# Two layers of an FFN interleaved across rows, with the next row's input prepared earlier

**Trace summary.** The page is one execution under the profiler, slowest core; times in us unless marked ns, Lnnn a source line. Parts: engine busy times, 40 slices in busy tenths (PEclk is TensorE's granted clock), DMA queues, the critical chain, the costliest instruction groups (busy, mean ns, idle before and its releaser), DMA issues.

```text
span 1529.6 us, 28299 instructions
## 1 busy us (share of the span) xinstructions
PE 1307.2 (85%) x9810; PEld 636.3 (42%) x9810; DVE 948.7 (62%) x1717; ACT 813.9 (53%) x1108; POOL 486.9 (32%) x728
## 2 busy tenths in 40 slices
PE   3446669899898998989888998989888998989999
PEld 1122324444444444444444444444434444444454
DVE  6545666766747676675756677575656667574352
ACT  1235465655636565564736565564646556474531
POOL 4144342424314242432424242331414243242210
PEclk8666779999999999999999999999999999999999
DMA  3110303021121302112120302212030211211110
GB/s 106 57 58 15 114 15 115 15 87 49 50 87 36 108 22 98 33 50 94 42 95 28 112 19 71 66 43 94 30 115 20 83 49 50 80 43 45 55 37 14
DMA packets 69268, 91.87 MB, mean 60 GB/s; under 512 B 11181, under 2 KB 40461, under 8 KB 69133
## 3 DMA queue, kind: packets, MB, share of 16 engines
q1 hardware_dynamic: 69132, 90.04, 17.8%
HBM read 36.97 MB, written 25.69 MB: 41 GB/s over the span
## 4 chain that ended last, share of the span: by engine, by line
PE 58%; DVE 16%; issue 13%; ACT 10%; DMA 1%; POOL 1%; SPq 1%; DVEq 1%; ACTq 0%; POOLq 0%
PE psC L1067 24%; PE psV L1020 8%; PE psA L927 6%; PE psA L945 5%; ACT probs L489 4%; PE psC L1079 4%; PE psV L1036 4%; DVE rm_diag L743 3%; PE psB L1002 3%; PE psA L937 2%; DVE rm_off L736 2%; ACT y L470 2%; DVE rm_off L734 2%; DVE rm_off L733 2%; PE psC L1048 1%
## 5 line engine op out<-in xcount | busy, mean ns | idle before, releaser
L489 ACT ACTIVATE probs<-psB,exp_scale 128x1024 f32<-128x1024 f32 x320 | 355.7, 1112 | 200.7 <-PE psB L1002 199.5
L1067 PE MATMUL psC<-h1h,w 128*128 128x512 f16 x1024 | 390.6, 381 | 20.1 <-DVE h1l L790 10.2
L1067 PE MATMUL psC<-h1l,w 128*128 128x512 f16 x1024 | 388.7, 380 | 0.0
L411 POOL TENSOR_SCALAR_AFFINE_SELECT probs<-probs 128x256 f32<-128x256 f32 (+1 forms) x448 | 193.8, 447 | 418.4 <-ACT probs L489 418.4
L419 POOL TENSOR_SCALAR_AFFINE_SELECT diag<-diag 128x1024 f32<-128x1024 f32 x128 | 140.8, 1100 | 501.9 <-ACT diag L497 501.9
L497 ACT ACTIVATE diag<-psA 128x1024 f32<-128x1024 f32 x128 | 131.3, 1026 | 177.5 <-PE psA L945 159.2
L733 DVE TENSOR_REDUCE rm_off<-psA 128x2 f32<-128x768 f32 x128 | 122.3, 956 | 160.2 <-PE psA L945 160.2
L790 DVE SCALAR_TENSOR_TENSOR h2l<-psC,h2h 128x512 f16<-128x512 f32 x128 | 88.0, 687 | 194.1 <-ACT h2h L522 178.9
L945 PE MATMUL psA<-kS,qS 64*128 64x128 f16 (+2 forms) x1792 | 134.1, 255 | 84.0 <-DVE rm_off L734 35.9
L1067 PEld LDWEIGHTS psC<-h1h,w 128*128 128x128 f16 x1024 | 99.9, 98 | 159.3 <-issue 51.3
L522 ACT ACTIVATE h2h<-psC 128x512 f16<-128x512 f32 x128 | 76.3, 596 | 160.7 <-PE psC L1067 160.7
(11 more groups left out here) (135 smaller groups left out, 1773.2 us busy)
## 6 DMA issues: line engine op xcount, KB each, us to landing
outs<-osum SPq DMA_DIRECT2D x64, 256.0 KB, 2.1
x_in<-in_L_attn_x SPq DMA_DIRECT2D x16, 512.0 KB, 8.2
qS<-qkh SPq DMA_DIRECT2D x32, 256.0 KB
kS<-qkh SPq DMA_DIRECT2D x32, 256.0 KB, 2.4
x<-in_L_attn_x SPq DMA_DIRECT2D x16, 512.0 KB, 3.8
att<-outs SPq DMA_DIRECT2D x32, 256.0 KB
rsum<-recips SPq DMA_DIRECT2D x32, 256.0 KB
out<-x SPq DMA_DIRECT2D x32, 256.0 KB, 2.2
```

Source lines behind the costliest of these rows:

```text
L411: last = pool.affine_select(out=d, in_=d, compare_op=ALU.is_ge, fill=0.0, base=0, pattern=[[0, d.shape[1]], [1, P]], channel_multiplier=-1)
L489: act.activation(probs[:, slot(par, u), :, :], psB[:, :, :], ACT.Exp, scale=exp_scale[:, 0:1]).then_inc(s_exp, 1)
L1067: last = pe.matmul(c_bank(w), weights[:, k, m * P:(m + 1) * P], act_in[part][:, k, :], start=(k == 0 and part == 0), stop=(k == k_last and ...
```

**Old kernel.**

- time, median of 3 runs (lowest to highest): 1527.33 us (1524.67 to 1531.36)
- time of the profiled execution, and its span: 1531.3 us, 1529.6 us
- TensorE (PE) busy: 1307.2 us, 85% of the span
- VectorE (DVE), ScalarE (ACT), GpSimd (POOL) busy: 948.7, 813.9, 486.9 us
- chain of work that ended last: PE 58%, DVE 16%, issue 13%, ACT 10%
- FFN eviction, high part (ACT, L522): mean of one 596 ns
- FFN eviction, low part (DVE, L790): mean of one 686 to 687 ns

**Task.**

```python
x = x + attention(layernorm(x))         # 16 heads of 16, causal softmax, output projection,
                                        # then a layernorm of its own with gamma and beta
x = x + ffn(layernorm(x))

def ffn(x):                             # weights are +1 or -1, given as booleans
    h = concatenate([x, -x], axis=-1)
    h = relu(s0 * (h @ sign(k0))) * 2   # first layer,  512 -> 1024
    h = relu(s1 * (h @ sign(k1))) * 2   # second layer, 1024 -> 1024
    return s2 * (h @ sign(k2))          # third layer,  1024 -> 256
```

**Patch.** The first layer of row `c` and the third layer of row `cr` (the row ahead, whose second layer has just ended) alternate in steps 62 to 93, by the string `MIX`; the second layer runs from step 94 to step 61 of the next iteration. The first layer uses banks 0 and 2 of `psC` in turn, the third layer bank 1 alone, for one half of the row after the other; the transposes of z use banks 2 and 0. The statistics and the normalization of the next row's x move from steps 58 to 74 to steps 10 to 24; the first projection to queries runs 5 steps after the transposes of x (2 before), and the steps of the other projections, the stacking DMAs, and the layernorms shift by 1 to 4 steps. The residual copy of x is loaded for row `c` at step 6 (before: for row `b` at step 68), and GpSimd adds beta to it in four quarters at steps 18, 22, 26 and 30 (before: in one operation at step 84). Cut to its core:

```diff
-        STEPS, FFN_AT = 96, 62
+        STEPS, MIX_AT = 96, 62
+        MIX = "11113311331133113311113333113333"
+        L2_AT = MIX_AT + len(MIX)
         UNIT_AT = [5 + u * 15 // 4 for u in range(NS)]
         PV_AT = [UNIT_AT[5 * g + 6] if 5 * g + 6 < NS else 82 for g in range(NG)]
-        DIVIDE_AT, PROJECT_AT = (14, 15), (18, 21)
-        Y_STATS_AT, Y_MEAN_AT, Y_NORM_AT = (21, 22, 25, 26), 31, 32
-        X1_AT, X1_STATS_AT, X1_MEAN_AT, Z_NORM_AT, Z_AT = (36, 38, 40, 42), (37, 39, 41, 43), 49, 50, 55
-        X_STATS_AT, X_MEAN_AT, X_NORM_AT = (58, 60, 62, 64), 70, 71
-        FINISH_AT = (FFN_AT - 8, FFN_AT)
-        X_AT, QK_AT, V_AT, MAX_AT = 80, (82, 83, 85, 87), (90, 92), 86
-        L1, L2 = KC * KF, KC * KF + KF * KF
+        X_STATS_AT, X_MEAN_AT, X_NORM_AT = (10, 11, 12, 13), 17, (18, 20, 22, 24)
+        DIVIDE_AT, PROJECT_AT = (15, 16), (19, 22)
+        Y_STATS_AT, Y_MEAN_AT, Y_NORM_AT = (22, 23, 25, 26), 32, (33, 34, 35, 36)
+        X1_AT, X1_STATS_AT, X1_MEAN_AT = (37, 39, 41, 43), (38, 40, 42, 44), 50
+        Z_NORM_AT, Z_AT, FINISH_AT = (51, 52, 53, 54), 56, (MIX_AT + 18, MIX_AT + 32)
+        X_AT, QK_AT, V_AT, MAX_AT = 80, (85, 86, 88, 90), (92, 94), 86
 
         def piece_at(step):
 
-            return (False, STEPS - FFN_AT + step) if step < FFN_AT else (True, step - FFN_AT)
+
+            if step < MIX_AT:
+                return False, 2, step + STEPS - L2_AT
+            if step < L2_AT:
+                layer = MIX[step - MIX_AT]
+                return layer == "1", int(layer), MIX[:step - MIX_AT].count(layer)
+            return True, 2, step - L2_AT
 
         def ends(step):
 
-            first, f = piece_at(step)
-            if f < L1:
-                return (first, f // KC) if f % KC == KC - 1 else (first, None)
-            if f < L2:
-                return (first, KF + (f - L1) // KF) if (f - L1) % KF == KF - 1 else (first, None)
+            first, layer, f = piece_at(step)
+            if layer == 1 and f % KC == KC - 1:
+                return first, f // KC
+            if layer == 2 and f % KF == KF - 1:
+                return first, KF + f // KF
             return first, None
 
         def c_bank(w):
-            return psC[:, w % 3, :]
+            return psC[:, (0, 2)[w % 2] if w < KF else (w - KF) % 3, :]
+
+        def z_bank(k):
+            return psC[:, (2, 0)[k], :]
+
+        def out_bank():
+            return psC[:, 1, :]
 
...
-                    if b is not None and step == FINISH_AT[1] + 6:
-                        if past(b, 1):
-                            sp.wait_ge(s_out, 32 * (b - 1))
-                        sp.dma_start(x1[1 - par][:, :, :], xv[b]).then_inc(s_res, 16)
-                    if an is not None and step == 86:
+                    if c is not None and step == 6:
+                        if past(c, 1):
+                            sp.wait_ge(s_out, 32 * (c - 1))
+                        sp.dma_start(x1[par][:, :, :], xv[c]).then_inc(s_res, 16)
+                    if an is not None and step == 87:
                         stack(an, 1 - par, 0)
                     if a is not None and step == 88:
                         shift(a, par)
                     if b is not None and step == 89:
                         recips_out(b, 1 - par)
-                    if an is not None and step == 90:
+                    if an is not None and step == 91:
                         stack(an, 1 - par, 1)
...
-                    if b is not None and step == 84:
-                        pool.wait_ge(s_res, 16 * (b + 1))
-                        pool.tensor_tensor(x1[1 - par][:, :, :], x1[1 - par][:, :, :],
-                                           beta_r[:, None, :].to_broadcast([P, NT, C]), ALU.add).then_inc(s_xb, 1)
+                    for n in range(NT):
+                        if c is not None and step == 18 + 4 * n:
+                            if n == 0:
+                                pool.wait_ge(s_res, 16 * (c + 1))
+                            pool.tensor_tensor(x1[par][:, n, :], x1[par][:, n, :], beta_r, ALU.add).then_inc(s_xb, 1)
...
             def z_transposed(c):
                 pe.wait_ge(ln2.s_out, NT * (c + 1))
                 for k in range(KC):
-                    if past(c) and k == 0:
-                        pe.wait_ge(s_cl, 2 * KF * c)
-                    if past(c) and k == 1:
-                        pe.wait_ge(s_fin, 2 * c - 1)
+                    if past(c):
+                        pe.wait_ge(s_cl, 2 * KF * c + k - 2)
                     for n in range(NT):
-                        last = pe.transpose(c_bank(k)[:, n * P:(n + 1) * P], y[:, n, k * P:(k + 1) * P], ident[:, :])
+                        last = pe.transpose(z_bank(k)[:, n * P:(n + 1) * P], y[:, n, k * P:(k + 1) * P], ident[:, :])
                     last.then_inc(s_z, 1)
 
-            def ffn_piece(c, f):
-                first = f < L1
-                w, k = divmod(f, KC) if first else (KF + (f - L1) // KF, (f - L1) % KF)
-                weights, act_in, k_last = (w0, zT, KC - 1) if first else (w1, h1, KF - 1)
-                if k == 0:
-                    if w == 0:
-                        pe.wait_ge(s_zl, 2 * c + 2)
-                    elif w == 2:
-                        if past(c):
-                            pe.wait_ge(s_fin, 2 * c)
-                    elif w > 2:
-                        pe.wait_ge(s_cl, 2 * KF * c + w - 2)
-                if w == KF:
-                    pe.wait_ge(s_cl, 2 * KF * c + k + 1)
-                m = w % KF
+            def ffn_first(c, f):
+                w, k = divmod(f, KC)
+                if w == 0 and k == 0:
+                    pe.wait_ge(s_zl, 2 * c + 2)
+                elif w >= 2 and k == 0:
+                    pe.wait_ge(s_cl, 2 * KF * c + w - 1)
                 for part in range(2):
-                    last = pe.matmul(c_bank(w), weights[:, k, m * P:(m + 1) * P], act_in[part][:, k, :],
-                                     start=(k == 0 and part == 0), stop=(k == k_last and part == 1))
-                if k == k_last:
+                    last = pe.matmul(c_bank(w), w0[:, k, w * P:(w + 1) * P], zT[part][:, k, :],
+                                     start=(k == 0 and part == 0), stop=(k == KC - 1 and part == 1))
+                if k == KC - 1:
                     last.then_inc(s_c, 1)
 
-            def ffn_out(c, f):
+            def ffn_second(c, f):
+                m, k = divmod(f, KF)
+                if m == 0:
+
+                    pe.wait_ge(s_cl, 2 * KF * c + max(k + 1, KF - 1 if k == 0 else 0))
+                elif m == 1 and k == 0:
+                    if past(c):
+                        pe.wait_ge(s_fin, 2 * c)
+                elif m > 2 and k == 0:
+                    pe.wait_ge(s_cl, 2 * KF * c + KF + m - 2)
+                for part in range(2):
+                    last = pe.matmul(c_bank(KF + m), w1[:, k, m * P:(m + 1) * P], h1[part][:, k, :],
+                                     start=(k == 0 and part == 0), stop=(k == KF - 1 and part == 1))
+                if k == KF - 1:
+                    last.then_inc(s_c, 1)
+
+            def ffn_third(c, f):
                 t, q = f // 4, f % 4
-                if t == 0:
-                    pe.wait_ge(s_cl, 2 * KF * c + (2 * KF if q == 3 else 2 * KF - 2))
-                o = c_bank(2 * KF + t // 2)[:, (t % 2) * C:(t % 2 + 1) * C]
+                if f == 0:
+                    pe.wait_ge(s_cl, 2 * KF * (c + 1))
+                elif f == 8:
+                    pe.wait_ge(s_fin, 2 * c + 1)
                 for k in (2 * q, 2 * q + 1):
                     for part in range(2):
-                        last = pe.matmul(o, h2[part][:, k, t * P:(t + 1) * P], w2[:, k, :],
-                                         start=(k == 0 and part == 0), stop=(k == KF - 1 and part == 1))
+                        last = pe.matmul(out_bank()[:, (t % 2) * C:(t % 2 + 1) * C], h2[part][:, k, t * P:(t + 1) * P],
+                                         w2[:, k, :], start=(k == 0 and part == 0), stop=(k == KF - 1 and part == 1))
                 if t % 2 and q == 3:
```

More of the change, by code:

```diff
@@ L437, in iteration @@
                     for n in range(NT):
-                        if c is not None and step == Y_NORM_AT + 1 + n:
+                        if c is not None and step == Y_NORM_AT[n] + 1:
                             y_gamma(c, n)
@@ L516, in z_high @@
                 act.wait_ge(s_z, 2 * c + k + 1)
-                act.activation(zT[0][:, k, :], c_bank(k), ACT.Copy).then_inc(s_zh, 1)
+                act.activation(zT[0][:, k, :], z_bank(k), ACT.Copy).then_inc(s_zh, 1)
             def ffn_high(c, w):
@@ L546, in iteration @@
                     for n in range(NT):
-                        if c is not None and step == Y_NORM_AT + n:
+                        if c is not None and step == Y_NORM_AT[n]:
                             norm_apply(lny, c, y, y, n)
-                        if c is not None and step == Z_NORM_AT + n:
```

(13 more changed lines are left out.)

**Effect.** Run time went down by 0.9%.

| | before | after |
|---|---|---|
| median time (runs) | 1527.12 us (5) | 1513.94 us (5) |
| ratio, with its 95% interval | | 0.991 (0.9891 to 0.9929) |
| span of the profiled run | 1529.6 us | 1512.2 us |

The change makes the kernel 0.9% faster by 13 us, where the forecast had 32 us. The profiled runs differ by 17.4 us, since that of before was the slowest of its five runs; what follows splits these 17.4 us.

The account below looks back on a forecast made before the run. TensorE, busy 78.13 of 85.4 us a row, was taken to bound the kernel; 2.3 us a row over some 15 rows, 35 us, less 3 us at the end, gave 1495 us, between 1466 and 1530 us.

Parts of the forecast that it names:

- the stage: 15 us with the first layer alone, ScalarE and VectorE full: evictions about half as often, 2.7 us of TensorE's idle time winnable.
- Gain of a steady row: Steady state, TensorE idle time: 2.3 us a row expected, of at most 7.3 us that can be won.
- the four statistics: VectorE's statistics of x, 4 x 413 ns, were to leave the full 15 us for steps 10 to 24.
- Number of rows that gain: Over the whole run, some 15 rows were to gain 2.3 us each.
- The sum: Whole kernel: 2.3 us a row over some 15 rows, 35 us, less 3 us at the end: 1495 us.
- Cost at the end: At the very end, about 3 us lost in all; the work of TensorE was to stay as it is.
- two stalls at the end: Third layer waits once for the last eviction and once for its only output bank, about 3 us in all.
- The earlier x: Normalizations and statistics leave for steps 10 to 24; with fewer evictions, 3 to 4 us of 15 off each full engine.
- The wait for x: x lands about when step 10 comes; VectorE may wait 1 to 3 us at its statistics, mostly hidden from TensorE.
- The feared slower kernel: Late x at step 10 blocks VectorE; TensorE loses 3 us a row beyond the mix's win: about 1540 us.
- Idle time at the transposes of z: Idle time elsewhere in the row, above all at the transposes of z, should stay.

**Why the prediction was right about the stage and wrong in its sum.**

**The main cause of the gain: the evictions of the first FFN layer were spread over twice as many steps, out of a stage in which ScalarE and VectorE were full.** In the kernel before, TensorE ran the first layer in steps 62 to 77. In the last 15 us ahead of the projection to queries those two engines were busy 4.85 to 5.00 of every 5 us, except for ScalarE at its end, and in ten steady rows (from row 4's maxima of the scores to row 14's) TensorE waited 16.4 us for the evictions of x, 13.4 us for those of the first layer and 6.5 us for those of the second. In the changed kernel none of these waits is left in TensorE's list of waits, which goes down to 3.6 us, and ten rows take 852.53 us in place of 879.05. With the alternation alone, and x prepared where it was before, ten rows take 852.69 us: the alternation, with the shift of the steps and of the residual's load that came with it, makes the whole of it. The alternation of layers as such is not needed for that: the kernel before with its FFN 16 steps later, the layers still one after another, so that the third layer, which has no evictions, fills steps 62 to 77, takes 832.28 us for ten rows and 0.9651 of the time (0.9605 to 0.9697, two runs). That kernel also loses the wait of the transposes of z, 16.6 us in ten rows before and 17.2 us in the changed kernel, so its lead over the change is not one of evictions alone.

The Trainium skill, "Perfetto Trace Analysis", section "Optimization Strategy", says that a kernel whose most-contended engine changes over time may gain by interleaving its regimes. The trace agrees, with 26.4 us in ten rows for the alternation alone, but the plain delay won 46.8 us there.

**Gain of a steady row: the number came out, in part by luck.** 2.3 us a row had been forecast from 2.7 us of idle time of TensorE in the 15 us in which, as the forecast has it, the first layer runs alone; 2.65 us were measured on average. But the three waits for evictions that left the list had come to 36.3 us in ten rows, more than forecast, and 18.3 us came back as waits of the output projection for the bias addition (14.1 us) and the division (4.2 us), which the forecast did not have. And the average is of two kinds of iteration. Those within a turn of the loop, like the one that the forecast was read from, went from 86.13 to 84.43 us on average and gained 1.7 us. Those across the end of a turn went from 89.68 to 86.08 and gained 3.6 us: in ten rows, 9.4 of the 26.5 us are a smaller loss at the turns of the loop. The forecast knew of no such loss, and why it shrank was not tested. The stage was also read roughly: the first layer's matmuls began at 924.75 us and the second layer's at 938.41, so that 1.2 of the 2.7 us, the wait ahead of the projection for the evictions of x, came behind the first layer; and the four statistics counted as relief of these 15 us, 930 to 945, had run at 923.1 to 926.0.

**Number of rows that gain: wrong.** The sum counted some 15 rows and 35 us; all rows together brought 27.5 us. The ten rows gained 26.5 us and rows 2 to 4 another 3.7 (172.6 us before, 169.0 after). But up to row 2 the changed kernel took 2.4 us longer (254.71 against 252.32 us), and the stretch from row 14 to 15 lost 0.3 us. So some 12 rows gained. In the first 200 us before, TensorE is busy 103.87 us at a mean granted clock of 0.70. Why the start took longer stays open; with x put back alone row 2 came at 253.26 us, with the division and the projection one step earlier at 250.54. The forecast had also taken 85.4 us for a row from one iteration; the ten rows before took 87.9 us each, since iterations of 86.1 us and of 88.5 to 91.1 us take turns.

**Cost at the end: wrong.** The forecast said that TensorE's work stays as it is and charged about 3 us for two stalls at the end. The work is the same in total, but with the first layer of a row spread over the third layer of the row ahead, the second and the third layer of every row come at least 16 pieces later, and the last row's come when nothing else is left. From the last row's maxima to the end the kernel takes 157.32 us in place of 147.20: 7.1 us more of TensorE's work (148.76 against 141.62 us busy) and 3.0 us more idle time. The two stalls were sized about rightly: there TensorE waits 1.4 us for the last eviction and 0.8 us for its only output bank. The 7 us of work had been left out. Every kernel with the alternation in it has such an end (157.3 us with x back in its old place), and the one with x alone has not (147.22 us). The delayed FFN without alternation pays for the work too (148.23 us busy), but not for the stalls, and takes 152.01 us.

So the profiled runs' 17.4 us are 1.3 at the start, 26.5 in ten rows, less 0.3 and less 10.1 us. Against the sum, 35 less 3 us, the rows fell 7.5 us short and the end cost 7.1 us more. By the medians the gain is 13.2 us; the further 4.2 us that the profiled pair differs by are a difference between runs.

**The earlier x brings nothing on top.** It had been counted on for a good part of the relief, 3 to 4 us of 15 from each full engine together with the evictions. Alone it wins 11.8 us in ten rows and 0.55% of the time, and all of that in the iterations across the end of a loop turn; on top of the alternation the ten rows stay as they are (852.69 without, 852.53 with it), and the ratios, 0.9887 (0.9846 to 0.9929) without and 0.991 (0.9891 to 0.9929) with it, cannot be told apart. Its price lies in steps 10 to 24. With the alternation alone the output projection on TensorE waits 9.3 us for the bias addition in ten rows; with the earlier x it is 14.1 us, and 4.2 us more for the division. Before the change neither was in its list.

**The wait for x: foreseen; that it is hidden is not shown.** VectorE waits 10.5 us in ten rows for x to land, 1.05 us a row, the lower end of the 1 to 3 us that were forecast. The forecast held it to be mostly hidden from TensorE. But the chain of work that ended last now has the load of x in it with 6% of the span, and one stretch of it leads from the landing over VectorE's statistics, division, reductions and bias addition to the output projection. With x loaded ahead of the attention's outputs the wait was gone, and ten rows took 854.38 us, no less than 852.53; but there the division waited 6.6 us for its own loads in its place. With the statistics 7 steps later it was gone too, but a wait for GpSimd, 40.7 us in ten rows, came in its place, so that run says nothing about it. The feared slower kernel, with the score reductions held up, did not come: TensorE's waits for them are 13.3 us in ten rows before and after.

**What the forecast did not see: one step.** The change also put the division and the projection one step later, so that VectorE's bias addition stands in the same step as, and behind, a row-maximum reduction of 1.22 us. With these two put one step back alone, the wait for the bias addition fell from 14.1 to 7.3 us, that for the division went from 4.2 to 5.0 us, and the time fell to 0.9802 of before (0.9766 to 0.9839), where the whole change has 0.991. Its profiled run (1505.07 us, where the median is 1500.03) is 8.9 us shorter than that of the change: 3.5 us of it in the ten rows, 4.5 us at the start. That the step costs time is shown; by which waits beyond the 3.5 us stays open.

**Idle time at the transposes of z stays:** right, 16.6 us in ten rows before and 17.2 us after.

**What to carry to other kernels.**

In a pipeline over rows, look first for the stage in which the eviction engines are full, and move work without evictions into it; shifting a whole chain of layers by a stage can do that with few constants, and did more here than interleaving two layers (832.28 against 852.69 us for ten rows). Before counting a gain per row, take the length of a row from several iterations, count the rows that are bound by what is removed, and charge the end of the program with the TensorE work that comes later. Where engines run fixed lists in order, a shift by one step can put a short instruction that another engine waits for behind a long one.

**What the runs showed of the hardware that was not expected.**

The steady iterations come in two lengths. The loop holds two iterations, and where one turn of it ends TensorE stood still for reasons that the profile does not name ("issue"): in ten rows before, 9.8 us in ten pieces, the longest 2.1 us. The same stage in two successive iterations before, first across the end of a turn, then within one:

```profile
957.32:962.32 5.00, 3.95 (x22) 1.89 (x21) 1.45 (x3) 0.60 (x1) 0.00 (x0) 1.00 0.45 139
871.19:876.19 5.00, 5.00 (x35) 2.37 (x34) 1.45 (x3) 0.63 (x2) 0.00 (x0) 1.00 0.50 155
```

TensorE was busy 3.95 of 5 us in the one and 5.00 us in the other. The clock adds to it. In two of the five iterations across a turn before, the mean granted clock was 0.98, and TensorE was busy 80.60 and 80.70 us for the 613 matmuls that took 79.10 to 79.16 us in the other three. In the first of the two it had been idle for 2.14 us in one piece when the granted clock fell to 0.50, which is the lower of its levels, 1.2 of 2.4 GHz:

```profile
440.00:442.00 2.00, 0.52 (x2) 0.25 (x3) 2.00 (x3) 0.00 (x0) 0.09 (x1) 0.84 0.06 16
442.00:444.00 2.00, 2.00 (x14) 0.74 (x14) 0.91 (x2) 0.05 (x1) 0.00 (x0) 0.50 0.00 0
```

In the changed kernel each of the ten iterations has 1.00.

So TensorE's busy time is no count of its work: the ten rows hold the same matmuls in every kernel (6121 to 6123 in the records), and it was 792.83 us before, 789.78 us after and 785.06 us with the FFN 16 steps later. Nearly all of the first difference is the clock in those two iterations; the second was not traced. The Trainium skill, "Perfetto Trace Analysis", section "Identifying the Most-Contended Engine", says that matmul occupancy is a poor measure of the distance to the roofline because matmuls are pipelined. These numbers agree that it is no measure of work, though they do not show that reason.
